# Where the reciprocal root of a variance is worked out, and five orders of work around it

**Profiler page.** How to read it: one execution, slowest core, us unless ns; L and a number is a source line. 1 busy time by engine, 2 the same in 40 slices (tenths; PEclk the granted TensorE clock), 3 DMA queues, 4 the chain that set the end, 5 groups by cost and what they waited for, 6 DMA issues and landing times.

```text
span 345.1 us, 7018 instructions
## 1 busy us (share of the span) xinstructions
PE 311.4 (90%) x2419; PEld 282.9 (82%) x2419; DVE 241.8 (70%) x463; ACT 170.3 (49%) x322; POOL 181.3 (53%) x256
## 2 busy tenths in 40 slices
PE   7998696987996999899989989998999899979994
PEld 7896574876895989788968987897889779968994
DVE  2268879669868586878587768767785977484543
ACT  3455564366324762575177438624752673265032
POOL 0670062477446457657656765576666567344013
PEclk9999999998998799999999999999999999999998
DMA  5971324250514010201210120103011101100000
GB/s 164 382 243 62 124 94 158 94 173 2 180 46 148 3 37 2 91 3 38 63 30 0 37 91 0 37 0 91 0 37 45 46 0 37 63 0 2 11 22 30
DMA packets 16271, 23.13 MB, mean 67 GB/s; under 512 B 1602, under 2 KB 13866, under 8 KB 16250
## 3 DMA queue, kind: packets, MB, share of 16 engines
q1 hardware_dynamic: 15418, 22.72, 19.9%
q10 hardware_dynamic: 832, 0.13, 0.2%
HBM read 15.87 MB, written 4.62 MB: 59 GB/s over the span
## 4 chain that ended last, share of the span: by engine, by line
PE 47%; POOL 16%; DVE 13%; issue 12%; DMA 6%; ACT 2%; POOLq 1%; SPq 1%; DVEq 0%
PE ps L672 5%; PE ps L718 5%; PE ps L719 4%; POOL t_lo L973 4%; POOL probs L966 4%; PE ps L658 3%; PE ps L638 3%; DMA x_ln<-in_x 3%; PE ps L763 3%; PE ps L764 3%; PE ps L765 3%; PE ps L639 3%; PE ps L640 3%; DMA wk_raw<-in_L_xattn_w_kv 3%; POOL xn_lo L978 2%
## 5 line engine op out<-in xcount | busy, mean ns | idle before, releaser
L847 ACT COPY pt<-ps 77x512 f32<-77x512 f32 x64 | 34.2, 582 | 68.8 <-PE ps L658 66.9
L982 POOL TENSOR_TENSOR h_lo<-hid,h_hi 128x256 fp32r<-128x256 f32 x48 | 35.2, 733 | 51.0 <-ACT h_hi L901 50.5
L966 POOL TENSOR_TENSOR probs<-probs,total 128x616 f32<-128x616 f32 x32 | 38.9, 1217 | 37.1 <-DVE total L1110 37.1
L973 POOL TENSOR_TENSOR t_lo<-t_all,t_hi 128x1232 fp32r<-128x1232 f32 x16 | 45.4, 2839 | 6.9 <-ACT t_hi L868 6.3
L638 PE MATMUL ps<-t_hi,xn_hi 128*128 128x308 f32 x128 | 40.8, 319 | 3.5 <-POOL xn_lo L978 3.5
L639 PE MATMUL ps<-t_lo,xn_hi 128*128 128x308 f32 x128 | 38.9, 304 | 0.0
L640 PE MATMUL ps<-t_hi,xn_lo 128*128 128x308 f32 x128 | 38.9, 304 | 0.0
L763 PE MATMUL ps<-wo_hi,o_hi 128*128 128x256 f32 x128 | 36.0, 281 | 0.4 <-issue 0.4
L1136 DVE SCALAR_TENSOR_TENSOR hid<-tanh_g,ps 128x256 f32<-128x256 f32 x48 | 20.0, 416 | 23.3 <-ACT tanh_g L895 20.5
L764 PE MATMUL ps<-wo_lo,o_hi 128*128 128x256 f32 x128 | 36.2, 283 | 0.0
L765 PE MATMUL ps<-wo_hi,o_lo 128*128 128x256 f32 x128 | 36.2, 282 | 0.0
(11 more groups left out here) (134 smaller groups left out, 871.8 us busy)
## 6 DMA issues: line engine op xcount, KB each, us to landing
x_ln<-in_x SPq DMA_DIRECT2D x11, 256.0 KB, 2.8
v<-v_scratch SPq DMA_DIRECT2D x8, 308.0 KB
v_scratch<-v_out SPq DMA_DIRECT2D x4, 512.0 KB, 2.7
stream<-in_x SPq DMA_DIRECT2D x8, 256.0 KB, 2.8
out<-stream SPq DMA_DIRECT2D x8, 256.0 KB, 2.2
wk_raw<-in_L_xattn_w_kv SPq DMA_DIRECT2D x4, 256.0 KB, 9.5
wq_raw<-in_L_xattn_w_q SPq DMA_DIRECT2D x1, 1024.0 KB, 9.5
wv_raw<-in_L_xattn_w_kv SPq DMA_DIRECT2D x1, 1024.0 KB, 10.4
```

Source lines behind the costliest of these rows:

```text
L966: nc.gpsimd.tensor_tensor(p, p, total[:, u, :].unsqueeze(2).to_broadcast([P, HG, K]), ALU.mult).then_inc(probs_done, 1)
L973: nc.gpsimd.tensor_tensor(t_lo[:, :, cols], t_all[:, :, n, cols], t_hi[:, :, cols].bitcast(F32), ALU.subtract).then_inc(tlo_done, 1)
L982: nc.gpsimd.tensor_tensor(h_lo[:, f, :], hid[:, f % 2, :], h_hi[:, f, :].bitcast(F32), ALU.subtract).then_inc(hlo_done, 1)
```

**Timings so far.**

| what | value |
|---|---|
| time, median of 3 runs (lowest, highest) | 345.96 us (345.94, 347.76) |
| time of the profiled execution, and its span | 346.87 us, 345.1 us |
| TensorE matmul busy | 311.4 us (90%) |
| VectorE busy | 241.8 us (70%) |
| GpSimd busy | 181.3 us (53%) |
| ScalarE busy | 170.3 us (49%) |
| TensorE waits for the normalised x1 (line 695) | 8.3 us, 6 times |
| TensorE waits for the low part of xn (line 638) | 3.5 us, 5 times |
| the chain that ended last, by engine | PE 47%, POOL 16%, DVE 13%, issue 12% |

**Computes.**

```python
x = x + xattn(_layernorm(x), ctx)    # xattn normalises again, with gamma and beta
x = x + ffn(_layernorm(x))           # this x is "x1" below

def _layernorm(x, eps=1e-05):
    m = jnp.mean(x, -1, keepdims=True); v = jnp.var(x, -1, keepdims=True)
    return (x - m) / jnp.sqrt(v + eps)

# xattn: 16 heads of 64, 77 context rows
scores = (xn @ w_q) . (context @ w_k);  attn = softmax(scores * SCALE)
out = ((attn @ v) @ w_out + b_out) * tanh(gate)
# ffn: 768 hidden
h = silu(x @ wg.T) * (x @ wu.T);  y = h @ wd.T
```

**Patch.** The stage LN leaves GpSimd's list, where it was 15 dependent steps (with one filler instruction between two of them). In every round VectorE now runs the steps that it ran in the last round before: 11 dependent instructions right behind the aggregation of mean and variance. The orders of the four computing engines are laid out anew, and the loop over pairs of rounds becomes nine rounds written out. The arithmetic of everything else is as it was.

```diff
-PE_ORDER = "S2 T0 S3 T1 X1T V0 XT G0 T2 G1 S0 G2 G3 T3 G4 V1 G5 S1 O0 O1 D0 D1".split()
-DVE_ORDER = "M2 LN1 LN Z2 X1 O0 M3 H0 Z3 H1 H2 M0 H3 H4 O1 H5 Z0 M1 R0 Z1 R1 AG Y0 Y1".split()
-ACT_ORDER = "Ta C0 C1 E2 X1 O0 X C2 t0 E3 t1 h0 Tb t2 h1 C3 t3 h2 t4 h3 O1 E0 h4 t5 h5 E1".split()
-POOL_ORDER = "Ta P2 X B h0 P3 h1 h2 h3 h4 Tb h5 P0 P1 LN".split()
+PE_ORDER = "T0 S2 T1 X1T S3 V0 XT G0 G1 T2 G2 S0 T3 G3 G4 V1 G5 S1 O0 O1 D0 D1".split()
+DVE_ORDER = "LN1 M2 LN Z2 X1 M3 O0 H0 Z3 H1 H2 M0 H3 H4 O1 H5 M1 Z0 Z1 R0 R1 AG Y0 Y1".split()
+ACT_ORDER = "Ta C0 C1 X1 E2 O0 X t0 E3 Tb t1 h0 t2 C2 h1 C3 t3 h2 E0 t4 O1 h3 t5 h4 h5 E1".split()
+POOL_ORDER = "P2 Ta X P3 h0 B h1 h2 h3 Tb h4 h5 P0 P1".split()
...
-    LN_STEPS = 3 + 12
+    LN_STEPS = 2 + 9
...
             body(0, ffn=False)
-            with eng.Fori(0, (B - 2) // 2) as pair:
-                body(2 * pair + 1)
-                body(2 * pair + 2, parity=0)
+            for b in range(1, B - 1):
+                body(b)
             body(B - 1, nxt=False)
             body(B, now=False, nxt=False)
 
...
-            def norm_scale(b):
-
-                if isinstance(b, int) and b == B - 1:
-                    return
-                done = [0]
-                pool.wait_ge(aggr_done, NT * (b + 1))
-
-                def step(ins):
-
-                    done[0] += 1
-                    ins.then_inc(ln_step, 1)
-                    if done[0] < LN_STEPS:
-                        pool.wait_ge(ln_step, LN_STEPS * b + done[0])
-
-                def carry():
-
-                    nc.gpsimd.tensor_tensor(spare_pool[:], consts[:, 0, 0:NT], consts[:, 1, 0:NT], ALU.mult)
-
-                step(nc.gpsimd.tensor_tensor(var_eps[:], mv[:, :, 1], consts[:, 0, 0:NT], ALU.add))
-                rsqrt(step, carry, rstd[:], var_eps[:], half_var[:], tmp[:])
-                assert done[0] == LN_STEPS
 
...
-                      "X": ("next", split_xn), "LN": ("now", norm_scale)}
+                      "X": ("next", split_xn)}
...
                     nc.vector.bn_aggr(mv[:, t, :], stats[:, t, :]).then_inc(aggr_done, 1)
-                if isinstance(b, int) and b == B - 1:
-                    last_norm_scale()
-
-            def last_norm_scale():
-
-                dve.wait_ge(aggr_done, NT * B)
-                done = [LN_STEPS * (B - 1)]
-
-                def step(ins, signals=1):
-                    done[0] += signals
-                    ins.then_inc(ln_step, signals)
-                    if done[0] < LN_STEPS * B:
+                norm_scale(b)
+
+            def norm_scale(b):
+
+                dve.wait_ge(aggr_done, NT * (b + 1))
+                done = [LN_STEPS * b]
+
+                def step(ins):
+                    done[0] += 1
+                    ins.then_inc(ln_step, 1)
+                    if done[0] < LN_STEPS * (b + 1):
                         dve.wait_ge(ln_step, done[0])
 
                 step(nc.vector.tensor_scalar(var_eps[:], mv[:, :, 1], EPS, None, ALU.add))
@@ -1196,8 +1166,8 @@
                     step(nc.vector.tensor_tensor(tmp[:], rstd[:], rstd[:], ALU.mult))
                     step(nc.vector.scalar_tensor_tensor(tmp[:], tmp[:], -0.5, var_eps[:], ALU.mult, ALU.mult))
 
-                    step(nc.vector.scalar_tensor_tensor(rstd[:], tmp[:], 1.5, rstd[:], ALU.add, ALU.mult),
-                         LN_STEPS - 10 if i == 2 else 1)
+                    step(nc.vector.scalar_tensor_tensor(rstd[:], tmp[:], 1.5, rstd[:], ALU.add, ALU.mult))
+                assert done[0] == LN_STEPS * (b + 1)
 
             def normalise_x1(b):
                 dve.wait_ge(ln_step, LN_STEPS * (b + 1))
```

More of the change, by code:

```diff
@@ L196, in xattn_ffn_kernel @@
         var_eps = sb("var_eps", [P, NT])
-        half_var = sb("half_var", [P, NT])
         rstd = sb("rstd", [P, NT])
@@ L200, in xattn_ffn_kernel @@
         spare = sb("spare", [P, 1])
-        spare_pool = sb("spare_pool", [P, NT])
         ps = whole.enter_context(nc.psum_tensor("ps", [P, 8, BANK], F32))
@@ L394, in parts, with rsqrt @@
             return [(psum_of(n), wqt_hi[:, pairs, :], wqt_lo[:, pairs, :])]
-        def rsqrt(step, carry, r, v, half, tmp):
+        def rsqrt(step, r, v, half, tmp):
             tt = nc.gpsimd.tensor_tensor
@@ L400, in rsqrt @@
             step(tt(half, v, consts[:, 1, 0:n], ALU.mult))
-            carry()
             step(nc.gpsimd.tensor_scalar(r.bitcast(I32), v.bitcast(I32), -0.5, RSQRT_SEED, ALU.mult, ALU.add))
@@ L944, in step @@
                     pool.wait_ge(s_ln, steps[0])
-            def nothing():
-                pass
             def x_scales():
@@ L955, in x_scales @@
                 step(nc.gpsimd.tensor_scalar(var1[:], mv1[:, :, 1], 1.0 + EPS, EPS * EPS, ALU.mult, ALU.add))
-                rsqrt(step, nothing, rstd1[:], var1[:], half1[:], tmp1[:])
+                rsqrt(step, rstd1[:], var1[:], half1[:], tmp1[:])
                 assert steps[0] == X_STEPS
```

**Estimate beforehand.** TensorE was taken to bound the rounds; 8.3 us from its wait for normalised x1, less about 1.5 us of new waits, gave some 6.5 us and a forecast of 339.5 us, range 334.5 to 345.

**After the run.** Faster: a run takes 3.0% less time than it did.

| | before | after |
|---|---|---|
| time, median of four runs (lowest, highest) | 345.95 us (344.67, 347.76) | 336.26 us (334.27, 338.88) |
| span of the profiled execution | 345.1 us | 333.7 us |
| rounds 2 to 6, us each | 31.75, 31.97, 31.70, 31.98, 31.75 | 31.43, 30.81, 31.17, 30.00, 30.01 |
| last round with attention (7) | 29.19 us | 27.83 us |

The ratio of the times is 0.9703, 95% interval 0.965 to 0.9755: 9.7 us, or 3%, are gone. (The ratio is worked out from the single runs and is not quite the quotient of the two medians, 0.972.

A forecast was written before the change was run, and what follows sets the result against it.

The forecast's parts named there:

- The bound and the waits: TensorE in a steady round: busy 30.0 of 32.0 us, so at most about 2 us a round, its waits, can be won.
- The two parts of that wait: TensorE's 8.3 us wait for normalised x1: GpSimd's small steps, 4.3 us, then VectorE's normalisation taking 2.89 instead of 0.73 us.
- the 1.4 us a round: TensorE's wait for normalised x1, expected to go, with x1 normalised near 171 instead of 175.1.
- the second part: VectorE's normalisation of x1 stands still while GpSimd's long subtraction runs: 2.89 us instead of 0.73 us.
- The cost on VectorE: VectorE pays 2.2 us a round for the root, but is busy 24.2 of 32.0 us and idles at this place.
- The loop: Writing out the loop over rounds should move almost nothing, as its turns show no gap.
- The sum: 8.3 us from TensorE's wait for x1, less about 1.5 us of new smaller waits: some 6.5 us, 339.5 us.
- The way to the other side: Subtraction behind P2 delays low part of xn for S0, 1.7 us in seven rounds, about 350 us; chance of slower 0.11.

**Why the prediction was right, and where it was wrong.**

The time, 336.26 us, lies within the range of 334.5 to 345 us, 3.2 us below the 339.5 us predicted. The direction was right. The cause that was given, the wait for x1 taken away by a shorter root and by a subtraction out of its way, does not carry the gain by itself, so that part of the number's nearness is luck, as the sum below shows.

**The main cause.** The kernel is faster because TensorE's order and the other engines' orders were laid out to match, so that TensorE has other work while it would wait for the other engines. In a steady round before, TensorE stood still for 1.29 us ahead of the transposes of the normalised x1 and 0.70 us ahead of the next batch's scores, and the round took 31.7 to 32.0 us; late rounds after take 30.00 us, with TensorE busy for 29.84. With the new orders but the root of the variance back on GpSimd the kernel took 333.7 us. With TensorE's order of before put back into that kernel it took 347.2 us; with TensorE's new order, the root on VectorE and the other engines' old orders it took 366.3 us. Moving a single stage back in the kernel after brought 341.2 us (the scores S3 ahead of the transposes of x1) or 348.6 us (the scores S0 ahead of the product G2 of the feed-forward part).

**The bound and the waits.** The prediction said that TensorE bounds the rounds and that at most about 2 us of each are to be had, the largest wait being that for the normalised x1. This held; 1.7 to 2.0 us is what rounds 5 and 6 lost, and 0.3 to 1.2 us rounds 2 to 4.

**The two parts of that wait.** It said that the wait came from the slow root on GpSimd and from VectorE standing still behind GpSimd's long subtraction, and that with both gone the 1.4 us a round would go. x1 is indeed normalised 3.6 us after its statistics, where it was 8.1. But the second part was enough: with the subtraction alone moved behind the softmax scaling P2, and the root as slow as before, no wait for x1 was left, and with the new orders and the root on GpSimd it was 0.15 us in a steady round. (The 1.4 us is a mean of six waits; one in the first round was 2.7 us, the others were 1.0 to 1.3 us.) What did not follow is that the kernel gets shorter by the wait: with the subtraction alone moved it took 350.7 us, and with the root alone on VectorE 346.4 us (ratio 0.9988), although TensorE's wait for x1 fell from 8.3 to 3.2 us there. In that run 5.5 us of waits came up for the low part of x1, which the next product of the chain needs, and most of them have their cause in the next step.

**The cost on VectorE.** It said that VectorE idles at just this place, so that its 2.2 us a round cost nothing. VectorE did stand idle there, 2.5 us in the round that begins at 167 us, and the root took 2.1 us. The step failed all the same: the root stands ahead of Y0 and Y1, which finish the result, in VectorE's list, the store of the result waits for these, and the load of the next x is behind the store in the same queue. That load was issued 3.0 to 3.2 us after the statistics before, 5.6 us after them with the root alone on VectorE (where the root also met the long subtraction), 3.4 us in the kernel after, and 2.6 us with the new orders and the root on GpSimd. VectorE waited for it 2.2, 13.1, 9.5 and 1.3 us in all. With the root alone on VectorE its wait of 1.3 to 1.7 us a round came out at TensorE as 0.6 to 1.0 us. In the kernel after, VectorE's wait for the load in rounds 2 to 6 was 2.04, 1.41, 1.78, 0.43 and 0.25 us, and the rounds took 31.43, 30.81, 31.17, 30.00 and 30.01 us; with the root on GpSimd they took 30.4 to 30.9 us. So the root on VectorE is worth some 0.4 us in a round where x comes in time and costs up to 0.8 us where it doesn't. Why it took from the issue of the load to VectorE's start 2.8 to 3.0 us in two of these rounds and 4.0 to 4.6 us in three is not shown. Over the whole kernel it was 336.3 us against 333.7 us with the root on GpSimd; the intervals of the two ratios (0.9703, 0.965 to 0.9755; 0.9635, 0.9586 to 0.9685) overlap, so it is shown that the root's new place isn't needed, and only likely that it costs something in all.

**The loop.** It said that writing it out moves almost nothing: with the loop put back 337.0 us against 336.3. Right.

**The sum.** It took 8.3 us less about 1.5 us that come back as new waits (6.8 us, given as some 6.5). Measured were 9.7 us. From 95 us on the waits that the profile lists for TensorE fell from 16.0 to 6.5 us. The wait for x1 gave 7.7 of these, and 3.8 us came back and not 1.5: 1.6 us for the low part of x1, 1.2 us for the next batch's x and 1.0 us for the softmax. But 3.5 us ahead of S0 and 2.0 us at two smaller places went as well, which the sum did not have. The two errors pull against each other, and that the time came out within 3.2 us is owed to this. Part of the first round's difference lies in the clock, below.

**The way to the other side.** It said that the subtraction behind P2 would bring the low part of xn too late for S0. The mechanism is real: with that exchange alone TensorE's waits for it rose from 3.5 to 11.1 us, some 1.8 us a round where 1.7 were given, and the kernel took 350.7 us where 350 were given. What keeps it out after the change is S0's place behind G2, and only just: in the round that begins at 163 us the low part of xn is ready at 177.32 and S0 starts at 177.42. With S0 moved back the kernel took 348.6 us, but the larger part of the new waits, 6.2 us against 4.1 us for the low part of xn, came by another way: ScalarE's list has the copy C2 of the transposed softmax behind t2, t2 needs the product G2, and the transposes T3 need C2.

**What to carry to other kernels.**

A wait that the profile shows is not its price. Before counting it as gain, list what the bound engine does between this product and the next ones that need other engines, and see whether that covers them. And where work moves into idle time of another engine, look at what stands behind it in that engine's list: here a store and, behind it, the load that the next stage needs. Where every engine runs a fixed list, the lists are one object: TensorE's new list without the others' made this kernel 20 us slower (with the root on VectorE), the others' without TensorE's changed nothing (with the root on GpSimd), both together saved 10 to 13 us. When a change holds a rewrite and a new layout, run each without the other before crediting the rewrite.

**What the runs showed of the hardware.**

Some instructions of VectorE stood still while GpSimd's long subtraction ran, however small they were. All that did were of the kind TENSOR_SCALAR, with their tensor in the on-chip memory SBUF and their result there: the first of the two that normalise x1, 2.57 us where one takes 0.41, and the first step of the root, 1.85 us for 128x2 numbers where it takes 0.17. Others went on. Timeline of the kernel after, GpSimd and VectorE at the same time:

```profile
173.21 2.86 POOL L966 TENSOR_TENSOR t_lo<-t_all,t_hi 128x1232 fp32r<-128x1232 f32 x1
```

```profile
173.25 0.80 DVE L1069 TENSOR_TENSOR probs<-ps,top 128x616 f32<-128x616 f32 x1
173.97 1.28 DVE L1091 TENSOR_TENSOR o_lo<-ps,o_hi 128x512 fp32r<-128x512 f32 x2
```

These have one of their two inputs in PSUM, TensorE's result memory, and took as long as at any other time. So did instructions with one tensor in SBUF and a result there that are of another kind: during the subtraction the sum over the softmax took 0.79 us, its reciprocal 0.20 us and the statistics of x1 0.43 and 0.18 us, as elsewhere. The Trainium skill, GPSIMD Engine Reference, Specifications, says that GpSimd's interfaces to SBUF are shared with VectorE, with contention for VectorE's instructions in a 2-port mode or with two inputs from SBUF. The traces agree as far as they go: no instruction with an input in PSUM was held, and of those with one tensor in SBUF only some were. That the held ones run in such a mode is not shown by any run here.

Before and after the change the granted clock of TensorE fell in the first of the rounds, and rounds 2 to 7 had 1.00. Before the change TensorE had stood idle for 2.66 us when it went on at 108.91 us. Timeline of TensorE, then the window behind it (stretch, length, busy by engine, clock):

```profile
108.91 0.66 PE L695 MATMUL ps<-ident,x_hat 128*128 128x128 f32 x4 [2.66 <-DVE x_hat L1206]
```

```profile
108.90:115.00 6.10, 6.09 (x32) 4.34 (x33) 4.36 (x9) 2.96 (x6) 1.22 (x1) 0.60 0.00 1
```

A clock of 0.60 over 6.1 us is a stretch mostly at the lower level, 1.2 GHz. After the change the same stretch had 0.72. The round that holds it took 34.30 us before, 32.93 us after, and 30.34 us with the root on GpSimd. A long wait can cost a second time, through the clock. The run with the subtraction alone moved shows the price: in rounds 2 to 6 TensorE waited 1.83 to 1.89 us ahead of S0 each time. In one of them the clock stayed, in the four others it fell behind the wait. Windows of these rounds, the one in which it stayed, one in which it fell, and the stretch right behind the wait in the latter:

```profile
202.33:234.46 32.13, 29.92 (x242) 27.72 (x241) 21.99 (x47) 17.19 (x34) 20.26 (x30) 1.00 0.12 34
234.46:268.09 33.63, 31.44 (x242) 29.23 (x241) 21.99 (x47) 17.19 (x34) 20.28 (x30) 0.95 0.11 33
```

```profile
249.30:252.50 3.20, 3.19 (x13) 3.20 (x14) 0.94 (x3) 0.83 (x1) 2.77 (x3) 0.53 0.00 0
```

With the same work and the same wait the rounds took 32.13 and 33.63 us: the fall cost 1.5 us. What decides whether it comes is not shown. Executions of one kernel differ together with it: after the change four executions took 334.27, 335.70, 336.82 and 338.88 us at mean clocks of 0.992, 0.988, 0.984 and 0.979.
